# Three buffers for turned probabilities, first page copies and last-layer weights moved, in a four-layer kernel with paged attention

## The chip, the cores and the metric

One core of a Trainium2 chip runs the whole program. The metric is the device time of one execution in microseconds (us), the median of the runs. The engines are TensorE (PE; its weight loads are listed apart as PEld), VectorE (DVE), ScalarE (ACT), GpSimd (POOL) and SyncE (SP), which here only issues DMAs. Each engine runs its own list of instructions in the order written and waits on semaphores.

## The reference

Four layers are added one after another to `x`, 8 rows (batches) of 128 tokens by 512 channels, in float32:

```python
x = x + L0(x)      # weight re-quantised to a codebook, plus a low-rank part
x = x + L1(x)      # dense layer, bias, and a low-rank adapter chosen per row
x = x + L2(x)      # attention: 32 query heads, 8 key/value heads of 128;
                   # 512 cached keys in 16 pages of 32, chosen by a block table, and 128 new ones
x = x + L3(x)      # x @ W.T + b + coeff * (x @ (2*mask - 1)), one 512x512 int32 mask per row
```

In L2 the queries and keys are normalised and rotated, `probs = softmax(where(valid, q k^T, -1e30))`, and the result is `(probs @ v) @ Wo.T`.

## The kernel before

Every product of two float32 operands is made of three passes of fp32r matmuls over a high part (rounded) and a low part (the rest): high by high, low by high, high by low (`passes`). So each operand has a copy ending in `H`, which mostly ACT writes, and one ending in `L`, which mostly DVE writes after it.

**Stages.** A setup block (L0's weight, sines), then a dense block (`dense`, L0 and L1), then `attention` (L2), then `last_layer` (L3). A block ends when every engine has come to its end; the next one starts on all engines together. In the dense block SP also loads the first nine chunks of the attention's weights (`wr<-in_wall`), which POOL splits into `wH` and `wL`.

**Attention.** There are 64 steps, one for each pair of key/value head `g` and row `b`, and a turn works on four of them at once: turn `n` of an engine does the scores and the softmax of step `n`, begins step `m = n + 1` (projections, rotation, keys), ends step `n - 1` (probabilities turned and multiplied by the values), and puts step `n - 2` through the output weights. `steps` gives the turns: -1, 0, 1, then a loop of two turns a pass up to 61, then 62 to 65 with parts missing. The order in a turn is written by hand for each engine, and an engine that comes to a wait holds up all that stands behind it.

- Ending a step takes five blocks `j` of 128 keys. `turn_probs(j)` is four transposes on PE into the PSUM tile `turned[BANK[j]]` (L536). `prob_part(j)` on ACT copies them to `ptH` (L332), on DVE makes `ptL` (L408). `times_values(j)` on PE multiplies both by the values into `p_o` (three matmuls, L60). `ptH` and `ptL` have two buffers each, so ACT waits for product `j - 2`.
- Beginning a step: `project_kv`, `project_q` (12 matmuls each into `p_q`), DVE's `q_w`, `q_w`, `q_u` (L475 to L479), POOL's sum `q_u` (L303), then `turn_queries` on PE (L595), `qH` on ACT (L388), `qL` on DVE (L408), and `score(0)` of the next turn. `turn_new_keys` (L586) stands between.
- `late` is the mask of keys that are not valid, a function of the row alone: ACT computes it (L369) in the middle of the turn before, in one of two buffers, and DVE's `masked_max` (L430) subtracts it.
- SP: `copy_pages` gathers the 16 pages of a step in DRAM (`gathered`, a ring of four) by 16 DMAs (L197) whose page numbers are read into registers; `load_pages` waits for them and brings them in as `k_raw` and `v_raw` (L206, L208); `load_weights` brings one weight chunk per turn (L215). In the attention block SP first issues a weight chunk, then the copies of three steps, then the loads of two steps.

**Last layer.** `w3` (1 MB, loaded during the attention by a DMA of its own) is split into `w3H` and `w3L` by ACT (L744) and DVE (L779) before the rows start. For each row: a mask of 1 MB is loaded (SP), turned into signs by ACT (L739), and PE does 12 matmuls into `pO` and 8 into `pS`.

Of the kernel before, what the change touches and what calls it, by code (L numbers as in the profile page):

```python
# [70 lines left out]

def attention(nc, acc, xTs, qA, qB, kA, kB, ident, key_no, late_from, pages, wH, wL, wr, wall, kv_cache,
              w3, w3T, w3_in):
# [7 lines left out]
    with ctx:  # L81
# [13 lines left out]
        gathered = nc.dram_tensor("gathered", [RING, 2, NPAGE * PAGE * P], FP32).ap()  # L95
# [20 lines left out]
        late = [sbuf(f"late{i}", [P, 2, HALF]) for i in range(2)]  # L116
# [6 lines left out]
        ptH = [sbuf(f"ptH{i}", [P, R * P], F32R) for i in range(2)]  # L123
        ptL = [sbuf(f"ptL{i}", [P, R * P], F32R) for i in range(2)]
# [35 lines left out]
        pages_copied = [sem(f"pages_copied{i}") for i in range(RING)]  # L160
# [26 lines left out]
        def _(sp):  # L187
            heads_of_pages = kv_cache.rearrange("n g a e -> (n g) a e")

            def copy_pages(m, slot):  # L190

                b, g = m % B, m // B
                _, numbers = nc.values_load_multi_w_load_instructions(
                    pages[0:1, bass.ds(b * NPAGE, NPAGE)], engines=(mybir.EngineType.SP,), min_val=0,
                    max_val=PAGES - 1, skip_runtime_bounds_check_because="they were clamped to the cache on the chip")
                for j in range(NPAGE):
                    sp.dma_start(gathered[slot, :, j * PAGE * P:(j + 1) * PAGE * P].rearrange("a (r e) -> r a e", r=16),  # L197
                                 heads_of_pages[bass.ds(numbers[j] * G + g, 1), :, :].rearrange(
                                     "o a (r e) -> r (o a) e", r=16)).then_inc(pages_copied[slot], 16)
# [116 lines left out]
        def _(act):  # L316
# [7 lines left out]
            def turn(n, p, outs, ends, works, begins):  # L324
# [3 lines left out]
                def prob_part(s, parity, j):  # L328
# [18 lines left out]
                if ends:  # L347
                    prob_part(n - 1, q, 0)
                    prob_part(n - 1, q, 1)
# [16 lines left out]
                if begins:  # L366

                    hold(act, act_passed, row_max_ok, n * R)
                    A.activation(late[q][:, :, :], key_no[:, :, :], ACT.Relu, bias=late_from[:, bass.ds(m % B, 1)],  # L369
                                 scale=HUGE).then_inc(late_ok, 1)  # L370
                if works:
                    soft(2)
                if ends:
                    prob_part(n - 1, q, 2)
                if works:
                    soft(3)
                if ends:
                    prob_part(n - 1, q, 3)
                    prob_part(n - 1, q, 4)
# [23 lines left out]
        def _(dve):  # L403
# [11 lines left out]
            def turn(n, p, outs, ends, works, begins):  # L415
# [3 lines left out]
                def prob_part(s, parity, j):  # L419

                    dve.wait_ge(pt_hi, s * JT + j + 1)
                    t = (parity + j) % 2
                    rest(ptL[t][:, :], turned[BANK[j]][:, :], ptH[t][:, :]
                         ).then_inc(pt_lo, 1)

                def masked_max(h):

                    s = scores[h % 2][:, :, 0:HALF]
                    hold(dve, dve_passed, scored, n * R + h + 1)
                    V.tensor_tensor_reduce(out=s, in0=s, in1=late[p][:, :, :], scale=1.0, scalar=LOWEST,  # L430
                                           op0=ALU.subtract, op1=ALU.max, accum_out=row_max[:, h:h + 1]
                                           ).then_inc(row_max_ok, 1)
# [15 lines left out]
                if ends:  # L448
                    prob_part(n - 1, q, 0)
# [10 lines left out]
                if ends:  # L460
                    prob_part(n - 1, q, 1)
                if works:
                    inverse(1)
                if ends:
                    prob_part(n - 1, q, 2)
# [17 lines left out]
                if ends:  # L483
                    prob_part(n - 1, q, 3)
                    prob_part(n - 1, q, 4)
# [20 lines left out]
        def _(pe):  # L506
            def turn(n, p, outs, ends, works, begins):
# [32 lines left out]
                def times_values(j):  # L540
# [5 lines left out]
                    t = (q + j) % 2  # L546
# [91 lines left out]
def last_layer(nc, acc, ident, coeffs, minus_one, mask, w3, w3_in, bias3, out):  # L638
# [3 lines left out]
    with ctx:  # L642
# [6 lines left out]
        def sem(name):  # L649
            return ctx.enter_context(nc.semaphore(name))  # L650

        w3H = sbuf("w3H", [P, C, D], F32R)
        w3L = sbuf("w3L", [P, C, D], F32R)
# [13 lines left out]
        w3_hi, w3_lo, row_ok, signs_ok, row_bias_ok = (sem(x) for x in (  # L667
            "w3_hi", "w3_lo", "row_ok", "signs_ok", "row_bias_ok"))
# [54 lines left out]
        def _(act):  # L723
# [19 lines left out]
            act.wait_ge(w3_in, 16)  # L743
            A.copy(w3H[:, :, :], w3[:, :, :]).then_inc(w3_hi, 1)  # L744
# [14 lines left out]
        def _(dve):  # L759
# [18 lines left out]
            dve.wait_ge(w3_hi, 1)  # L778
            V.tensor_tensor(w3L[:, :, :], w3[:, :, :], w3H[:, :, :].bitcast(FP32), ALU.subtract).then_inc(w3_lo, 1)  # L779
# [4 lines left out]
        def _(pe):  # L784
# [22 lines left out]
            pe.wait_ge(w3_lo, 1)  # L807
# [3 lines left out]
def program(nc, x, xT, seqlens, adapter, table, coeff, mask, codebook, w0, scale_log, loraA, loraBT,  # L811
            w1T, bias1, a1T, b1, scaling, wall, wqn, wkn, kv_cache, w3T, bias3, invf, out):
# [25 lines left out]
    with outer:  # L838
# [12 lines left out]
        w3 = sbuf(outer, "w3", [P, C, D])  # L851
        w3_in = semaphore(outer, "w3_in")
# [8 lines left out]
        with prep:  # L861
            c1 = prep
            w0TH = sbuf(c1, "w0TH", [P, C, D], F32R)
# [17 lines left out]
            with setup:  # L881
# [5 lines left out]
                QB = w3  # L887
# [197 lines left out]
            with dense:  # L1085
                c = dense
                w1r = w3
# [20 lines left out]
                (small_steps, table_steps, neg_ok) = counted(c, "small_steps", "table_steps", "neg_ok")  # L1108
# [29 lines left out]
                def _(sp):  # L1138
# [9 lines left out]
                    sp.wait_ge(w1_in, 64)  # L1148

# [78 lines left out]
                def _(dve):  # L1228
# [38 lines left out]
                    do(V.tensor_scalar(pages[:, :], pgf[:, 1, :], 0.0, float(PAGES - 1), ALU.max, ALU.min))  # L1267
# [42 lines left out]
                def _(pe):  # L1310
# [53 lines left out]
                  kv_cache, w3, w3T, w3_in)  # L1364
        weights.close()
        last_layer(nc, acc, ident, coeffs, minus_one, mask, w3, w3_in, bias3, out)
# [62 lines left out]
```

## Time and profile before

| | |
|---|---|
| median of 3 runs | 1363.32 us (1363.14 to 1363.93) |
| the profiled execution | 1362.13 us, of which its span is 1360.3 us |
| busy | PE 91%, PEld 78%, DVE 72%, POOL 66%, ACT 58% of the span |
| mean granted clock of TensorE | 0.978 of full speed |
| setup, dense block | to about 60 us, to 139.98 us |
| attention | 139.98 to 1310.03 us; score(0) of turn 0 starts at 187.24 us |
| steady turns | score(0) of one turn at 221.57 us, of the 28th after it at 706.74 us: 17.33 us each |
| last layer | from 1310.03 us |

A line of the timeline gives the start of an instruction in us, its length, the engine and the line of the kernel, output and inputs, how many were merged (x4), and in brackets how long its engine was idle before it and who released it. A share of busy time covers stages with different limits, so what matters is which wait ends last at each place.

### The profile page before, as it was taken

What the parts mean: (1) busy time and instruction counts of PE and PEld (TensorE: products, weight loads), DVE (VectorE), ACT (ScalarE), POOL (GpSimd) and SP (SyncE); (2) the same over time, 40 slices, a digit from 0 to 9 for tenths busy, and PEclk for the clock granted to TensorE, in tenths of its full rate; (3) what the DMA queues carried; (4) which work ended last, traced back from release to release, by engine and by line L of the source; (5) the groups of instructions that cost most, each with busy time, mean ns of one, the idle gap of its engine ahead of it and who ended that gap; (6) DMA issues with size and microseconds to landing.
All of it is one profiled execution on the core that took longest, in us unless ns stands there. A gap on an engine that the chain in (4) does not pass through costs nothing. (4 is left out here: it accounts for less than half of the span.)

```text
span 1360.3 us, 31156 instructions
## 1 busy us (share of the span) xinstructions
PE 1232.7 (91%) x6992; PEld 1055.8 (78%) x6992; DVE 981.8 (72%) x2203; ACT 790.7 (58%) x1625; POOL 897.0 (66%) x1289
## 2 busy tenths in 40 slices
PE   2299239999999999999999999999999999999978
PEld 0178238888888888888888888888888888888757
DVE  7567137777777777777777777777777777777733
ACT  3142126666666666666666666666666666666544
POOL 5685137777777777777777777777777777777511
PEclk9999669999999999999999999999999999999999
DMA  4130133333333333333333333333333333332035
GB/s 167 39 93 10 41 89 108 83 80 81 76 78 76 77 77 80 80 80 80 80 80 80 80 80 80 81 80 80 80 81 80 80 80 81 80 80 56 1 120 198
DMA packets 235192, 110.04 MB, mean 81 GB/s; under 512 B 152609, under 2 KB 218402, under 8 KB 234786
## 3 DMA queue, kind: packets, MB, share of 16 engines
q1 hardware_dynamic: 235170, 109.78, 31.4%
q8 instruction: 9, 0.15, 0.0%
q14 instruction: 13, 0.11, 0.0%
HBM read 107.60 MB, written 35.65 MB: 105 GB/s over the span
## 5 line engine op out<-in xcount | busy, mean ns | idle before, releaser
L339 ACT ACTIVATE prob<-scores,bias,q_inv 128x640 f32<-128x640 f32 x256 | 226.5, 885 | 303.0 <-DVE bias L436 303.0
L408 DVE TENSOR_TENSOR ptL<-turned,ptH 128x512 fp32r<-128x512 f32 x320 | 221.0, 691 | 128.4 <-ACT ptH L332 128.3
L430 DVE CUSTOM_DVE_ANT_0 scores<-scores,late 128x640 f32<-128x640 f32 x256 | 211.6, 827 | 36.7 <-PE scores L60 36.7
L256 POOL TENSOR_SCALAR prob<-prob,den_inv 128x640 f32<-128x640 f32 x256 | 205.7, 804 | 19.3 <-DVE den_inv L441 19.3
L332 ACT CAST ptH<-turned 128x512 fp32r<-128x512 f32 x320 | 179.8, 584 | 61.8 <-PE turned L536 57.0
L60 PE MATMUL scores<-kH,qH 128*128 128x320 f32 x512 | 164.9, 322 | 36.7 <-DVE qL L408 34.9
L536 PE MATMUL turned<-ident,prob 128*128 128x128 f32 x1280 | 192.3, 273 | 0.0
L60 PE MATMUL p_q<-wH,xH 128*128 (+1 forms) x512 | 179.8, 351 | 2.8 <-DVE xL L408 2.3
L536 PEld LDWEIGHTS turned<-ident,prob 128*128 128x128 f32 x1280 | 160.2, 141 | 26.8
L60 PE MATMUL p_q<-wH,xL 128*128 (+1 forms) x512 | 174.5, 341 | 0.0
L60 PE MATMUL p_q<-wL,xH 128*128 (+1 forms) x512 | 173.8, 339 | 0.0
L60 PE MATMUL p_o<-ptH,vH 128*128 128x512 f32 x320 | 149.1, 466 | 13.9 <-DVE ptL L408 13.5
L60 PE MATMUL scores<-kH,qL 128*128 128x320 f32 x512 | 158.8, 310 | 0.0
L60 PE MATMUL scores<-kL,qH 128*128 128x320 f32 x512 | 158.6, 310 | 0.0
L60 PEld LDWEIGHTS scores<-kH,qH 128*128 128x128 f32 x512 | 96.7, 189 | 57.3 <-DVE qL L408 35.7
L309 POOL TENSOR_SCALAR q_mean<-q_sums 128x4 f32<-128x4 f32 x64 | 12.3, 193 | 187.3 <-DVE q_sums L496 187.3
L303 POOL TENSOR_TENSOR q_u<-q_u,q_w 128x512 f32<-128x512 f32 x64 | 82.1, 1283 | 75.7 <-DVE q_u L479 75.7
L60 PE MATMUL p_o<-ptH,vL 128*128 128x512 f32 x320 | 126.6, 396 | 0.0
L60 PE MATMUL p_o<-ptL,vH 128*128 128x512 f32 x320 | 126.3, 395 | 0.0
L60 PEld LDWEIGHTS p_q<-wH,xH 128*128 128x128 f32 x512 | 98.5, 192 | 11.6 <-DVE xL L408 2.5
L60 PEld LDWEIGHTS p_q<-wL,xH 128*128 128x128 f32 x512 | 98.4, 192 | 10.5
L60 PEld LDWEIGHTS p_q<-wH,xL 128*128 128x128 f32 x512 | 98.6, 192 | 8.0
(215 smaller groups left out, 2982.8 us busy)
## 6 DMA issues: line engine op xcount, KB each, us to landing
gathered<-in_kv_cache SPq DMA_DIRECT2D x1024, 32.0 KB, 2.1
wr<-in_wall SPq DMA_DIRECT2D x71, 320.0 KB, 3.2
k_raw<-gathered SPq DMA_DIRECT2D x64, 256.0 KB, 3.6
v_raw<-gathered SPq DMA_DIRECT2D x64, 256.0 KB, 3.9
raw_mask<-in_mask SPq DMA_DIRECT2D x8, 1024.0 KB, 5.5
acc<-in_x SPq DMA_DIRECT2D x1, 2048.0 KB, 10.4
xTs<-in_xT SPq DMA_DIRECT2D x1, 2048.0 KB, 14.8
out<-y SPq DMA_DIRECT2D x8, 256.0 KB, 2.2
```

What stands on the lines that cost most here:

```text
L60: return nc.tensor.matmul(o, l, r, start=start, stop=stop)
L256: done = Gp.tensor_scalar(prob[p][:, h, :], prob[p][:, h, :], den_inv[p][:, h:h + 1], 1.0, ALU.mult, ALU.mult)
L303: Gp.tensor_tensor(q_u[:, :, :], q_u[:, :, :], q_w[:, :, :], ALU.add).then_inc(q_ready, 1)
L309: Gp.tensor_scalar(q_mean[:, :], q_sums[:, :], 1.0, P * EPS, ALU.mult, ALU.add).then_inc(q_mean_ok, 1)
L332: A.copy(ptH[(parity + j) % 2][:, :], turned[BANK[j]][:, :]).then_inc(pt_hi, 1)
L339: A.activation(prob[p][:, h, :].rearrange("p (a k) -> p a k", a=2), scores[h % 2][:, :, 0:HALF], ACT.Exp, bias=bias[p][:, h:h + 1], scale= ...
L408: return V.tensor_tensor(o, full, high.bitcast(FP32), ALU.subtract)
L430: V.tensor_tensor_reduce(out=s, in0=s, in1=late[p][:, :, :], scale=1.0, scalar=LOWEST, op0=ALU.subtract, op1=ALU.max, accum_out=row_max[:, ...
L536: last = nc.tensor.transpose(turned[BANK[j]][:, h * P:(h + 1) * P], prob[buffer][:, h, j * P:(j + 1) * P], ident[:, :])
```

## The change

1. **Turned probabilities.** `ptH` and `ptL` get a third buffer, block `j` uses buffer `j % 3`, and ACT's copy of block `j` waits for product `j - 3` only (counted over the steps: `j - 1` or `j - 2` in its semaphore). On PE, blocks 3 and 4 are turned one product earlier.
2. **Mask of late keys.** To have room, `late` has one buffer, and ACT computes it at the end of its turn, after all four `masked_max` of the turn.
3. **First page copies.** The 48 copies of steps 0 to 2 are issued by SP at the end of the dense block, after the nine weight chunks and a wait for the clamped page table. In the attention block SP starts with the loads of steps 0 and 1; the weight chunk comes third.
4. **Last layer's weights.** `w3` goes through the same chunks as the attention's weights, behind head 7: the chunks 64 to 70, which were repeats of the first ones before. The DMA of `w3`, ACT's `w3H` and DVE's `w3L` in the last layer are gone. `page_copier` holds `copy_pages` as it was. The tile that setup and dense block shared with `w3` is now `spare`.

```diff
+def page_copier(nc, sp, pages, kv_cache, gathered, pages_copied):
...
-        late = [sbuf(f"late{i}", [P, 2, HALF]) for i in range(2)]
+        late = sbuf("late", [P, 2, HALF])
...
-        ptH = [sbuf(f"ptH{i}", [P, R * P], F32R) for i in range(2)]
-        ptL = [sbuf(f"ptL{i}", [P, R * P], F32R) for i in range(2)]
+        ptH = [sbuf(f"ptH{i}", [P, R * P], F32R) for i in range(3)]
+        ptL = [sbuf(f"ptL{i}", [P, R * P], F32R) for i in range(3)]
...
-                sp.dma_start(wr[:, :], wall[bass.ds(m % (G * CHUNKS), 1), :, :].rearrange("o p n -> (o p) n")
+                sp.dma_start(wr[:, :], wall[bass.ds(m, 1), :, :].rearrange("o p n -> (o p) n")
...
-            load_weights(LEAD)
-            for m in range(3):
-                copy_pages(m, m)
             load_pages(0, 0, 0, 1)
             load_pages(1, 1, 1, 1)
+            load_weights(LEAD)
             turn(0, 0)
-            sp.dma_start(w3[:, :, :], w3T).then_inc(w3_in, 16)
...
                     act.wait_ge(prob_turned, s * JT + j + 1)
-                    wait(act, pv_done, s * JT + j - 1)
-                    A.copy(ptH[(parity + j) % 2][:, :], turned[BANK[j]][:, :]).then_inc(pt_hi, 1)
+                    wait(act, pv_done, s * JT + (j - 1 if j < 2 else j - 2))
+                    A.copy(ptH[j % 3][:, :], turned[BANK[j]][:, :]).then_inc(pt_hi, 1)
...
-                if begins:
-
-                    hold(act, act_passed, row_max_ok, n * R)
-                    A.activation(late[q][:, :, :], key_no[:, :, :], ACT.Relu, bias=late_from[:, bass.ds(m % B, 1)],
-                                 scale=HUGE).then_inc(late_ok, 1)
...
                     A.copy(oH[:, :], p_o[:, :]).then_inc(o_hi, 1)
+                if begins:
+
+                    wait(act, row_max_ok, m * R)
+                    A.activation(late[:, :, :], key_no[:, :, :], ACT.Relu, bias=late_from[:, bass.ds(m % B, 1)],
+                                 scale=HUGE).then_inc(late_ok, 1)
...
                 if ends:
+                    turn_probs(n - 1, q, 3)
                     times_values(1)
-                    turn_probs(n - 1, q, 3)
+                    turn_probs(n - 1, q, 4)
                     times_values(2)
-                    turn_probs(n - 1, q, 4)
...
-            act.wait_ge(w3_in, 16)
-            A.copy(w3H[:, :, :], w3[:, :, :]).then_inc(w3_hi, 1)
...
                     sp.wait_ge(w1_in, 64)
+                    sp.wait_ge(pages_ok, 1)
+                    copy_pages = page_copier(nc, sp, pages, kv_cache, gathered, pages_copied)
+                    for m in range(3):
+                        copy_pages(m, m)
```

PE's own order in a looped turn, from the end of `project_q` on, before. `p_o` rows are a product with the values, `turned<-ident,prob` a block turned, `scores<-ident,k_rot` the new keys turned:

```order
L60 MATMUL p_o<-ptH,vH 128x512
L60 MATMUL p_o<-ptH,vL 128x512
L60 MATMUL p_o<-ptL,vH 128x512
L536 MATMUL turned<-ident,prob 128x128 x4
L542 REGISTER_ALU
L60 MATMUL p_o<-ptH,vH 128x512
L60 MATMUL p_o<-ptH,vL 128x512
L60 MATMUL p_o<-ptL,vH 128x512
L536 MATMUL turned<-ident,prob 128x128 x4
L585 REGISTER_ALU
L586 MATMUL scores<-ident,k_rot 128x128
```

And of the changed kernel, at the same place:

```order
L536 MATMUL turned<-ident,prob 128x128 x4
L60 MATMUL p_o<-ptH,vH 128x512
L60 MATMUL p_o<-ptH,vL 128x512
L60 MATMUL p_o<-ptL,vH 128x512
L534 REGISTER_ALU
L536 MATMUL turned<-ident,prob 128x128 x4
L60 MATMUL p_o<-ptH,vH 128x512
L60 MATMUL p_o<-ptH,vL 128x512
L60 MATMUL p_o<-ptL,vH 128x512
L585 REGISTER_ALU
L586 MATMUL scores<-ident,k_rot 128x128
```

Each of the two blocks moved up past one product of three matmuls; between block 4 and the new keys there is now a product.

ACT's order in the same turn, before: the weight chunk, the mask of late keys, and the third exponential of the turn.

```order
L365 ISA
L365 COPY wH<-wr 128x640
L369 ISA
L369 ACTIVATE late<-key_no,late_from 128x640
L336 REGISTER_ALU
L339 ACTIVATE prob,den<-scores,bias,q_inv 128x640
```

And at the end of ACT's turn in the changed kernel, up to the first copy (`xH`) of the next turn:

```order
L385 CAST qH<-turned 128x512
L388 ACTIVATE p_q<-p_q 128x512
L390 REGISTER_ALU
L392 CAST oH<-p_o 128x512
L396 ISA
L396 ACTIVATE late<-key_no,late_from 128x640
L324 ISA
L324 COPY xH<-xTs 128x512
```

`late` stands behind `oH` and ahead of `xH`, and before the first `masked_max` that reads it.

SP across the border of dense block and attention, before (the two branches are the border; the copies go on for 48 DMAs):

```order
L1147 DMA wr<-in_wall 128x640 x9
L1085 UNCONDITIONAL_BRANCH
L186 UNCONDITIONAL_BRANCH
L215 DMA wr<-in_wall 128x640
L193 TENSOR_LOAD pages
L197 ISA
L197 DMA gathered<-in_kv_cache 16x2x256
```

And in the changed kernel the end of the 48 copies, and what follows the border:

```order
L83 DMA gathered<-in_kv_cache 16x2x256
L1080 UNCONDITIONAL_BRANCH
L202 UNCONDITIONAL_BRANCH
L211 DMA k_raw<-gathered 128x16x32
L213 DMA v_raw<-gathered 128x4x128
L211 DMA k_raw<-gathered 128x16x32
L213 DMA v_raw<-gathered 128x4x128
L220 DMA wr<-in_wall 128x640
L79 TENSOR_LOAD pages
```

The copies now lie ahead of the border, the loads behind it, and the weight chunk behind the loads.

## Rows read from the trace of the kernel before

**Rows 1.** PE's waits, whole span: who waited for whom, us in total, times, longest

```profile
PE scores L60 <- DVE qL L408: 34.9, 1, 34.9
PE p_o L60 <- DVE ptL L408: 13.5, 66, 1.9
```

**Rows 2.** Timeline of SP, dense block and start of the attention

```profile
65.15 37.13 SPq L1147 DMA_DIRECT2D wr<-in_wall  x9
...
139.98 0.33 SPq L215 DMA_DIRECT2D wr<-in_wall  x1
141.76 38.75 SPq L197 DMA_DIRECT2D gathered<-in_kv_cache  x48
```

**Rows 3.** Timeline of ACT, end of the dense block and turn -1

```profile
139.13 0.58 ACT L1204 COPY xTs<-pX 128x512 f32<-128x512 f32 x1
...
185.45 0.62 ACT L384 CAST kH<-k_raw 128x512 fp32r<-128x512 f32 x1 [39.56 <-DMA v_raw<-gathered]
```

**Rows 4.** Timeline of PE, turn -1 to turn 0

```profile
151.68 0.66 PE L595 MATMUL turned<-ident,q_u 128*128 128x128 f32 x4 [2.68 <-POOL q_u L303]
187.24 0.63 PE L60 MATMUL scores<-kH,qH 128*128 128x320 f32 x1 [34.91 <-DVE qL L408]
```

**Rows 5.** Busy time and granted clock (PEclk) of two stretches

```profile
147.00:152.00 5.00, 2.32 (x12) 1.61 (x11) 1.35 (x3) 0.00 (x0) 2.21 (x4) 0.99 0.15 41
152.00:187.00 35.00, 0.34 (x4) 0.10 (x1) 0.90 (x3) 1.55 (x4) 0.00 (x0) 0.53 0.28 64
```

**Rows 6.** Timeline of PE in a steady turn, after project_q

```profile
701.54 0.40 PE L60 MATMUL p_o<-ptH,vH 128*128 128x512 f32 x1
...
702.25 0.60 PE L536 MATMUL turned<-ident,prob 128*128 128x128 f32 x4
...
703.38 0.60 PE L536 MATMUL turned<-ident,prob 128*128 128x128 f32 x4
703.81 0.27 PE L586 MATMUL scores<-ident,k_rot 128*128 128x128 f32 x1
704.25 0.50 PE L60 MATMUL p_o<-ptH,vH 128*128 128x512 f32 x1 [0.16 <-DVE ptL L408]
...
705.05 0.60 PE L595 MATMUL turned<-ident,q_u 128*128 128x128 f32 x4
...
706.74 0.41 PE L60 MATMUL scores<-kH,qH 128*128 128x320 f32 x1
```

**Rows 7.** Timeline of DVE, same turn

```profile
702.51 0.68 DVE L479 TENSOR_TENSOR q_u<-p_q,qA 128x512 f32<-128x512 f32 x1
...
703.50 0.69 DVE L408 TENSOR_TENSOR ptL<-turned,ptH 128x512 fp32r<-128x512 f32 x1 [0.24 <-ACT ptH L332]
...
708.20 0.83 DVE L430 CUSTOM_DVE_ANT_0 scores<-scores,late 128x640 f32<-128x640 f32 x1
```

**Rows 8.** Timeline of ACT, same turn and the next

```profile
702.88 0.59 ACT L332 CAST ptH<-turned 128x512 fp32r<-128x512 f32 x1 [0.35 <-PE turned L536]
...
706.69 0.59 ACT L395 CAST oH<-p_o 128x512 fp32r<-128x512 f32 x1
...
714.86 0.83 ACT L369 ACTIVATE late<-key_no,late_from 128x640 f32<-128x640 f32 x1
```

**Rows 9.** Timeline of POOL, same turn

```profile
703.37 1.27 POOL L303 TENSOR_TENSOR q_u<-q_u,q_w 128x512 f32<-128x512 f32 x1 [1.11 <-DVE q_u L479]
```

**Rows 10.** SP's waits, whole span

```profile
SPq L56 <- POOL wL L298: 25.0, 44, 0.8
```

**Rows 11.** Timeline of ACT, turn 64 and the last layer's first rows

```profile
1299.42 0.59 ACT L332 CAST ptH<-turned 128x512 fp32r<-128x512 f32 x1 [4.76 <-PE p_o L60]
...
1315.21 2.00 ACT L739 ACTIVATE signs<-raw_mask,minus_one 128x2048 fp32r<-128x2048 int32 x1 [1.75 <-DMA raw_mask<-in_mask]
...
1321.48 2.01 ACT L739 ACTIVATE signs<-raw_mask,minus_one 128x2048 fp32r<-128x2048 int32 x1 [3.28 <-DMA raw_mask<-in_mask]
```

**Rows 12.** Chain that ended last, in order of time, last layer

```profile
1324.73 1.81 PE pS L60 x8
```

More of the change, by code:

```diff
@@ L69, in passes, with copy_pages @@
     return done
+def page_copier(nc, sp, pages, kv_cache, gathered, pages_copied):
+    heads_of_pages = kv_cache.rearrange("n g a e -> (n g) a e")
+    def copy_pages(m, slot):
+        b, g = m % B, m // B
+        _, numbers = nc.values_load_multi_w_load_instructions(
+            pages[0:1, bass.ds(b * NPAGE, NPAGE)], engines=(mybir.EngineType.SP,), min_val=0,
+            max_val=PAGES - 1, skip_runtime_bounds_check_because="they were clamped to the cache on the chip")
+        for j in range(NPAGE):
+            sp.dma_start(gathered[slot, :, j * PAGE * P:(j + 1) * PAGE * P].rearrange("a (r e) -> r a e", r=16),
+                         heads_of_pages[bass.ds(numbers[j] * G + g, 1), :, :].rearrange(
+                             "o a (r e) -> r (o a) e", r=16)).then_inc(pages_copied[slot], 16)
+    return copy_pages
 def attention(nc, acc, xTs, qA, qB, kA, kB, ident, key_no, late_from, pages, wH, wL, wr, wall, kv_cache,
-              w3, w3T, w3_in):
+              gathered, pages_copied):
     ctx = ExitStack()
@@ L159, in attention @@
         kv_in = [sem("kv_in0"), sem("kv_in1")]
-        pages_copied = [sem(f"pages_copied{i}") for i in range(RING)]
         def hold(engine, passed, semaphore, value):
@@ L187, in _ @@
         def _(sp):
[L188 to L199, printed above, removed]
+            copy_pages = page_copier(nc, sp, pages, kv_cache, gathered, pages_copied)
             def load_pages(m, p, slot, times):
@@ L417, in turn, with prob_part @@
                 m = n + 1
-                def prob_part(s, parity, j):
+                def prob_part(s, j):
                     dve.wait_ge(pt_hi, s * JT + j + 1)
-                    t = (parity + j) % 2
-                    rest(ptL[t][:, :], turned[BANK[j]][:, :], ptH[t][:, :]
-                         ).then_inc(pt_lo, 1)
+                    rest(ptL[j % 3][:, :], turned[BANK[j]][:, :], ptH[j % 3][:, :]).then_inc(pt_lo, 1)
                 def masked_max(h):
@@ L429, in masked_max @@
                     hold(dve, dve_passed, scored, n * R + h + 1)
-                    V.tensor_tensor_reduce(out=s, in0=s, in1=late[p][:, :, :], scale=1.0, scalar=LOWEST,
+                    V.tensor_tensor_reduce(out=s, in0=s, in1=late[:, :, :], scale=1.0, scalar=LOWEST,
                                            op0=ALU.subtract, op1=ALU.max, accum_out=row_max[:, h:h + 1]
@@ L635, in _, with last_layer @@
             steps(pe, turn)
-def last_layer(nc, acc, ident, coeffs, minus_one, mask, w3, w3_in, bias3, out):
+def last_layer(nc, acc, ident, coeffs, minus_one, mask, wH, wL, bias3, out):
     ctx = ExitStack()
@@ L650, in sem @@
             return ctx.enter_context(nc.semaphore(name))
-        w3H = sbuf("w3H", [P, C, D], F32R)
-        w3L = sbuf("w3L", [P, C, D], F32R)
+        w3H = wH[:, 0:C * D].rearrange("p (c n) -> p c n", c=C)
+        w3L = wL[:, 0:C * D].rearrange("p (c n) -> p c n", c=C)
         bi3 = sbuf("bi3", [P, D])
@@ L666, in last_layer @@
         bias_in, mask_in = sem("bias_in"), [sem("mask_in0"), sem("mask_in1")]
-        w3_hi, w3_lo, row_ok, signs_ok, row_bias_ok = (sem(x) for x in (
-            "w3_hi", "w3_lo", "row_ok", "signs_ok", "row_bias_ok"))
+        row_ok, signs_ok, row_bias_ok = (sem(x) for x in ("row_ok", "signs_ok", "row_bias_ok"))
         row_turned, t_hi, t_lo, o_done, s_done, part_ok, y_ok = (sem(x) for x in (
@@ L806, in _ @@
             turn_row(0, 0)
-            pe.wait_ge(w3_lo, 1)
             all_rows(pe, turn)
 def program(nc, x, xT, seqlens, adapter, table, coeff, mask, codebook, w0, scale_log, loraA, loraBT,
-            w1T, bias1, a1T, b1, scaling, wall, wqn, wkn, kv_cache, w3T, bias3, invf, out):
+            w1T, bias1, a1T, b1, scaling, wall, wqn, wkn, kv_cache, bias3, invf, out):
     outer = ExitStack()
@@ L850, in program @@
         minus_one = sbuf(outer, "minus_one", [P, 1])
-        w3 = sbuf(outer, "w3", [P, C, D])
-        w3_in = semaphore(outer, "w3_in")
+        gathered = nc.dram_tensor("gathered", [RING, 2, NPAGE * PAGE * P], FP32).ap()
+        pages_copied = [semaphore(outer, f"pages_copied{i}") for i in range(RING)]
         weights = ExitStack()
@@ L862, in program @@
             c1 = prep
+            spare = sbuf(c1, "spare", [P, C, D])
             w0TH = sbuf(c1, "w0TH", [P, C, D], F32R)
@@ L1363, in program @@
         attention(nc, acc, xTs, qA, qB, kA, kB, ident, key_no, late_from, pages, wH, wL, wr0, wall,
-                  kv_cache, w3, w3T, w3_in)
+                  kv_cache, gathered, pages_copied)
+        last_layer(nc, acc, ident, coeffs, minus_one, mask, wH, wL, bias3, out)
         weights.close()
-        last_layer(nc, acc, ident, coeffs, minus_one, mask, w3, w3_in, bias3, out)
 def kernel(**inputs):
```

42 lines of the change are left out of this document (22 added, 20 removed).

## The prediction

> **What bounds the kernel now.** I read PE's waits first. Two matter: one wait of 34.9 us for the low part of the queries, and 66 short ones, 13.5 us in all, before products with the values [rows 1]. Everything else on PE is small against its 91% busy share, so a gain can come from these two places and from the border into the last layer; elsewhere PE is the bound and only fewer or cheaper PE instructions would help, which the change does not bring.
>
> The long wait: turn -1 has turned its queries at 151.68, and score(0) of turn 0 starts at 187.24 [rows 4]. Followed back, DVE's qL waits for ACT's copy of the cached keys, which waited 39.56 us for the DMA of v_raw and started at 185.45 [rows 3]. That load stood behind 48 page copies that SP issued one by one from 141.76 for 38.75 us [rows 2], about 0.8 us each with the reading of the page numbers. So the start of the attention is bound by SP's issue, not by bytes.
>
> The short waits: in a steady turn block 3 is turned at 702.25, its ptL is made on DVE at 703.50, and product 3 starts at 704.25 [rows 6, 7]. PE does one product, block 4 and the new keys in that time, and that is not enough.
>
> **The page copies.** SP's ninth weight chunk is issued by 65.15 + 37.13 = 102.28 [rows 2]; its wait for the clamped page table is then long satisfied, since DVE makes it at the start of the block. From the end of the weight chunk's issue (139.98 + 0.33 = 140.31) to the first copy it took 1.45 us, and the copies 38.75. So SP comes to its end at 102.28 + 1.45 + 38.75 = 142.48. ACT ends the dense block at 139.71 now, and the next block starts 0.27 later [rows 2, 3]. The cover is therefore not whole: the border moves from 139.98 to about 142.75, and these 2.8 us are paid by all engines. What is late next is the chain of turn -1: its queries turned come 151.68 + 0.66 - 139.98 = 12.36 us after the border. Then qH, qL and the first pass: from a turned block of queries to score(0) a steady turn takes 706.74 - 705.05 - 0.60 = 1.09 [rows 4, 6]. The key load needs 185.45 - 180.51 = 4.9 us from SP's first free moment to ACT [rows 2, 3] and is there long before 12.36. Score(0) starts at 142.75 + 12.36 + 1.09 = 156.2 instead of 187.24: **31.0 us**. The weight chunk now stands behind four loads, but ACT wants it in turn 0 only, over 20 us after the border. Bounds: were the copies issued a fifth slower beside the dense block, 8 us less; were they free, 2.8 more.
>
> The clock comes in here. In the stretch in which PE turned the queries the granted clock was 0.99; in the 35 us of waiting it was 0.53, and the first pass of score(0) took 0.63 us against 0.41 in a steady turn [rows 4 to 6]. After the change PE stands still for 1.1 us only before score(0). I add 0.6 us: the score itself is shorter by an estimated 0.8 us (six passes) at the higher level (2.4 against 1.2 GHz), but the first maximum then soon waits for POOL's q_inv. Bounds 0 and 1.5. The Trainium skill says (TensorE: Matmul & The Clock Gate, "HAM oscillation") that idle gaps of TensorE bring its clock down and that work between them at half speed is the price. By that rule the border, where PE now idles longer, could not get worse than it is, since turn -1 starts at the low level already.
>
> **Blocks turned ahead.** From the start of product 1 to product 3 PE now takes 704.25 - 701.54 = 2.71 us [rows 6]. The pieces: product and block turned 702.25 - 701.54 = 0.71 and 703.38 - 702.25 = 1.13 for block, switch back and product together; the new keys 0.11 to 0.19. In the new order (block 3, product 1, block 4, product 2, new keys) the same work takes 1.13 + 1.13 + 0.11 to 0.19 = 2.37 to 2.45: one more switch between transposes and products, about 0.08, is in it. Can ptL be there? DVE is busy with q_u to 703.19, an inverse of 0.07 follows, so ptL of block 3 starts at 703.18 or so instead of 703.50; ACT's copy, which came at 702.88 after waiting 0.35 for PE, can start at 702.53 and end at 703.12 [rows 7, 8]. From ptL's start to the product it is 704.25 - 703.50 = 0.75, so product 3 can start at 703.93, 2.39 after the end of project_q. PE's order and DVE come out level, and the gain is 0.26 to 0.34; I take 0.30. Next in line is the sum q_u of POOL: 703.37 + 1.27 = 704.64 [rows 9], with 0.05 for the signal 704.69, against queries turned at 703.95 + 0.80 = 704.75 [rows 6]. It is just early enough. What follows (qH, qL, score(0)) hangs on the queries turned and moves with them. 62 looped or near-looped turns (1 to 62) by 0.30: **18.6 us**. Lower bound: minus 62 x 0.08 = -5, if a wait stays where it is and only the switch is added; upper 21.
>
> The third buffer by itself buys little in steady turns: ACT waits there for PE's blocks, not for products. In turn 64 it does: ACT's copy waited 4.76 us for product 0 [rows 11]. With the buffer free the copy comes some 1.4 us earlier, and the last products follow closer: **1.0 us** as an estimate, bounds 0 and 1.5.
>
> **The mask of late keys.** ACT's oH starts at 706.69; late takes 0.83 and would end at about 708.0, and the first maximum starts at 708.20 [rows 7, 8]. So it is hidden by 0.15 us behind DVE's own work (qL, sums, oL): cost nothing. Without that cover DVE waits, and behind it the first exponential; PE needs that one only for score(2), four products' lengths later. xH moves back by 0.8 and is needed after the first maximum only. The third exponential gains nothing, since it waits for its bias anyway.
>
> **SP in steady turns** waited 25.0 us in 44 turns for POOL's wL [rows 10], 0.57 a turn of 17.33: its own work is about 16.8 to 17.0 a turn. PE's new turn is 17.03. SP keeps up, barely, and its loads run a whole turn ahead of use.
>
> **Last layer.** With w3H and w3L gone, product rows can start 3 us earlier. But signs of row 0 are done at 1315.21 + 2.00 and those of row 1 at 1321.48 + 2.01 = 1323.49, both after waiting for the mask's DMA, whose issue is not moved; the sign products of row 1 start at 1324.73 [rows 11, 12]. The gain ends there: 1324.73 - 1323.53 = **1.2 us**. After that PE is the bound again. The weights arrive in chunks that were loaded and split anyway; they cost nothing. Bounds 0 (PE at its lower clock from the stops) and 1.5. The DMA of w3 that falls away hid behind turn 0.
>
> **Sum.** 31.0 + 0.6 + 18.6 + 1.0 + 1.2 = 52.4. The profiled execution took 1362.1, which gives 1309.7; the median of the runs lies 1.2 above it, so a median near 1310.5. I say 1310.
>
> **The rivals.**
> - *No gain in the steady turns* (chance 0.15). DVE or POOL holds product 3 or the queries where they are. For it: DVE's q_u chain, PE's own order and POOL's sum lie within 0.1 us of each other. Against it: each of them, worked out, comes earlier than now. Time: 1310 + 18.6 = 1329; with half the gain, 1319.
> - *SP decides* (0.08). If a turn of SP is over 17.03, or its copies in the dense block are a fifth slower, loads fall behind by the difference each turn. The turn's lead of the loads pays for much of it. Time 1312 to 1320.
> - *More than forecast* (0.09): the border waits less, the clock stays high through turns 0 and 1, and the turn drops by 0.34. Time 1301 to 1304.
> - *The one-buffer mask holds the turn* (0.02), the case on the other side. DVE waits for late behind oH, oH for product 4, so maximum, bias, exponential and score(2) would form a ring through the turn. It begins to cost DVE when late ends 0.15 us later than worked out, and decides the sign when it adds (52.4 / 62) = 0.85 us to a turn's 17.33: then 1363, and slower beyond. Against it: PE has three groups of other work between score(0) and score(2).
> - *As forecast* (0.66), own range 1305 to 1315.
>
> **The numbers.** The time is that of the forecast, 1310. The range 1303 to 1324 takes in the forecast, most of the case of more, SP's case and half of the case of no gain in steady turns. About 0.2% is what a measurement of this kernel can tell from no change. Faster by more than that: 0.97; within it: 0.01; slower: 0.02.
>
> **What would show it.** SP's last copy issued at about 142.5 and the attention starting at 142.8, with no wait of over 3 us on PE before score(0) at 156; steady turns of 17.0 with the wait before product 3 gone or under 0.1; the first maximum not waiting for late; signs of row 1 still started by the DMA, and pS of row 1 right behind them. I am wrong if a turn stays at 17.3, if the copies take longer than 39 us beside the dense block, or if the border waits for them to land.

## The result and the profile after

| | before | after |
|---|---|---|
| median of the runs beside each other | 1363.62 us (1363.14 to 1367.18, 4 runs) | 1328.37 us (1327.51 to 1329.55, 4 runs) |
| ratio | | 0.9737, 95% interval 0.9718 to 0.9755 |
| profiled execution, its span | 1362.1, 1360.3 us | 1329.55, 1327.7 us |

The change brings 35 us of the 52 that were forecast, and 1328 lies outside the range of 1303 to 1324. The span fell by 32.6 us: 29.9 up to score(0) of turn 0 (187.24 to 157.33), 2.0 from there to the end of the attention (1122.8 to 1120.8), 0.7 in the last layer (50.3 to 49.6). The forecast had 31.0 + 0.6, then 18.6 + 1.0, then 1.2.

PE's waits of the changed kernel, whole span, columns as in [rows 1]:

```profile
PE p_o L60 <- DVE ptL L410: 2.3, 2, 1.9
...
PE scores L60 <- DVE qL L410: 1.0, 1, 1.0
```

Both waits that the prediction read in [rows 1] seem to be gone: 34.9 us became 1.0, and of the 66 short waits two are listed. (The list has no wait under 0.15 us; in every second turn one of 0.13 us is left before product 3, as the next part shows.) Whoever stops here must wonder why the steady turns gained nothing. The page of the profile shows it twice, in POOL's normalisation, which had 804 ns as its mean before, and in TensorE's weight loads for the turned blocks (their waits of 21.7 us, 61 times, have no counterpart before):

```profile
L258 POOL TENSOR_SCALAR prob<-prob,den_inv 128x640 f32<-128x640 f32 x256 | 231.9, 906 | 39.8 <-DVE den_inv L441 39.8
...
L536 PEld LDWEIGHTS turned<-ident,prob 128*128 128x128 f32 x1280 | 155.0, 141 | 40.5 <-issue 21.7
```

**The start.** SP of the changed kernel (start, duration), which answers to [rows 2]:

```profile
65.20 36.16 SPq L1143 DMA_DIRECT2D wr<-in_wall  x9
102.85 39.05 SPq L83 DMA_DIRECT2D gathered<-in_kv_cache  x48
144.28 0.39 SPq L211 DMA_DIRECT2D k_raw<-gathered  x1
```

and PE at the start of the attention, against [rows 4]:

```profile
155.28 1.05 PE L595 MATMUL turned<-ident,q_u 128*128 128x128 f32 x4 [2.53 <-POOL q_u L305]
157.33 0.63 PE L60 MATMUL scores<-kH,qH 128*128 128x320 f32 x1 [1.00 <-DVE qL L410]
```

The copies took 39.05 us beside the dense stage, 38.75 before, and SP was done at 141.90. The border came at 144.28 all the same, since the dense stage itself ended later in this execution (ACT's last copy of it ran to 143.43 + 0.58 = 144.01); the last section shows why. From the border to score(0) it is 13.05 us. Its first pass takes 0.63 us as before, and the five behind it 0.47, where a steady turn has 0.41 and 0.31.

**A steady turn.** PE turns the queries (L595) at these times, with block 0 (L536) and the first score behind them in the first two turns; each line has start and duration:

```profile
673.91 0.66 PE L595 MATMUL turned<-ident,q_u 128*128 128x128 f32 x4
...
675.22 0.65 PE L536 MATMUL turned<-ident,prob 128*128 128x128 f32 x4
675.91 0.41 PE L60 MATMUL scores<-kH,qH 128*128 128x320 f32 x1
...
691.54 0.60 PE L595 MATMUL turned<-ident,q_u 128*128 128x128 f32 x4
...
692.75 0.65 PE L536 MATMUL turned<-ident,prob 128*128 128x128 f32 x4
693.23 0.41 PE L60 MATMUL scores<-kH,qH 128*128 128x320 f32 x1
...
708.56 0.66 PE L595 MATMUL turned<-ident,q_u 128*128 128x128 f32 x4
...
726.20 0.60 PE L595 MATMUL turned<-ident,q_u 128*128 128x128 f32 x4
```

The intervals are 17.63, 17.02, 17.64. Before, they were 17.32 to 17.36. Every second turn is as short as the prediction worked out, 17.03; the others lose what these gain, and the mean over turns 3 to 60 is 17.320 against 17.325. In the slow turn the first score starts 2.00 us behind the queries, in the fast one 1.69. POOL and DVE between them, first the slow turn's:

```profile
672.56 1.30 POOL L305 TENSOR_TENSOR q_u<-q_u,q_w 128x512 f32<-128x512 f32 x1 [1.13 <-DVE q_u L479]
673.84 1.25 POOL L258 TENSOR_SCALAR prob<-prob,den_inv 128x640 f32<-128x640 f32 x1
...
684.40 0.80 POOL L258 TENSOR_SCALAR prob<-prob,den_inv 128x640 f32<-128x640 f32 x1
```

```profile
673.73 0.68 DVE L410 TENSOR_TENSOR kL<-k_raw,kH 128x512 fp32r<-128x512 f32 x1
674.33 0.28 DVE L410 TENSOR_TENSOR kL<-scores,kH 128x128 fp32r<-128x128 f32 x1
...
684.58 0.63 DVE L436 SCALAR_TENSOR_TENSOR bias<-row_max,q_inv 128x1 f32<-128x1 f32 x1
...
701.89 0.18 DVE L436 SCALAR_TENSOR_TENSOR bias<-row_max,q_inv 128x1 f32<-128x1 f32 x1
```

DVE subtracts the cached keys from 673.73; POOL's last normalisation is issued at 673.84, beside it, and takes 1.25 us instead of 0.79. It ends at 675.09, and block 0 of the next step, the last work of PE's pass, starts at 675.22. That holds in both turns (1.23 at 691.38), but in the slow one the branch of PE's loop of two turns follows, and score(0) starts 0.69 us behind the block instead of 0.48. Half a turn later the late score pays again: the third bias, one number per partition, comes 0.18 us after POOL has begun to normalise and takes 0.63 us instead of 0.16 to 0.18. Behind it stand the maximum, q_w, q_u and ptL of block 3, so that product 3 is late again, 0.40 us behind the new keys; in the other turn it is 0.09:

```profile
690.33 0.27 PE L586 MATMUL scores<-ident,k_rot 128*128 128x128 f32 x1
690.73 0.50 PE L60 MATMUL p_o<-ptH,vH 128*128 128x512 f32 x1
...
707.65 0.27 PE L586 MATMUL scores<-ident,k_rot 128*128 128x128 f32 x1
707.74 0.49 PE L60 MATMUL p_o<-ptH,vH 128*128 128x512 f32 x1
```

The Trainium skill (SBUF — State Buffer, "SBUF: two separate sides") says that VectorE, when both of its inputs are in SBUF, and GpSimd share one pair of ports as an exclusive lock, and that the second of them blocks for the whole instruction. The rows agree: the cached keys' subtraction and the bias read SBUF twice; the new keys' subtraction reads PSUM once and keeps its 0.28 us.

**The last layer.** The chain that ended last in the changed kernel, against [rows 11, 12]:

```profile
1278.16 6.55 DMA raw_mask<-in_mask
...
1284.73 2.01 ACT signs L738
...
1292.10 1.82 PE pS L60 x8
```

### The profile page after: what moved, and what is told of

It is laid out like the page before. It is cut to its first block and busy times, and to the rows that moved or that the text cites. A ratio compares the mean times of both kernels' runs of the same rounds, so it can differ in the third digit from the quotient of the medians.

```text
span 1327.7 us, 31091 instructions
## 1 busy us (share of the span) xinstructions
PE 1238.0 (93%) x6992; PEld 1042.9 (79%) x6992; DVE 989.0 (74%) x2202; ACT 782.4 (59%) x1624; POOL 923.2 (70%) x1289
## 5 line engine op out<-in xcount | busy, mean ns | idle before, releaser
L410 DVE TENSOR_TENSOR ptL<-turned,ptH 128x512 fp32r<-128x512 f32 x320 | 217.0, 687 | 91.5 <-ACT ptH L334 88.6
L258 POOL TENSOR_SCALAR prob<-prob,den_inv 128x640 f32<-128x640 f32 x256 | 231.9, 906 | 39.8 <-DVE den_inv L441 39.8
L536 PE MATMUL turned<-ident,prob 128*128 128x128 f32 x1280 | 195.8, 276 | 0.3 <-DVE ptL L410 0.2
L536 PEld LDWEIGHTS turned<-ident,prob 128*128 128x128 f32 x1280 | 155.0, 141 | 40.5 <-issue 21.7
L334 ACT CAST ptH<-turned 128x512 fp32r<-128x512 f32 x320 | 176.2, 583 | 15.7 <-PE turned L536 15.7
L60 PE MATMUL p_o<-ptH,vH 128*128 128x512 f32 x320 | 154.2, 482 | 6.3 <-DVE ptL L410 2.3
L60 PEld LDWEIGHTS scores<-kH,qL 128*128 128x128 f32 x512 | 96.9, 189 | 8.1
```

Of the source, the lines that this page charges most:

```text
L60: return nc.tensor.matmul(o, l, r, start=start, stop=stop)
L258: done = Gp.tensor_scalar(prob[p][:, h, :], prob[p][:, h, :], den_inv[p][:, h:h + 1], 1.0, ALU.mult, ALU.mult)
L334: A.copy(ptH[j % 3][:, :], turned[BANK[j]][:, :]).then_inc(pt_hi, 1)
L410: return V.tensor_tensor(o, full, high.bitcast(FP32), ALU.subtract)
L536: last = nc.tensor.transpose(turned[BANK[j]][:, h * P:(h + 1) * P], prob[buffer][:, h, j * P:(j + 1) * P], ident[:, :])
```

## The experiments

Each kernel ran with the kernel before on the same chip. Three batches; the medians of before were 1362.77, 1363.78 and 1363.87 us.

**Copies alone.** The kernel before with the page copies in the dense stage and nothing else of the change:

```
+ sp.wait_ge(pages_ok, 1)
+ for m in range(3):
+     copy_pages(m, m)          # behind the ninth weight chunk, dense stage
```

> The kernel before with only the third part of the change: 48 page copies at the end of the dense block, the first weight chunk behind the page loads. If the whole of the measured gain is the start of the attention, this is 1332 to 1334 us (29.9 us of the trace, or up to 31), the attention starts at about 142.8 us, and its steady turns stay at 17.32. If the other parts bring a share of the gain that the trace hides, it stays above 1336.

Measured: 1332.46 us (1331.56 to 1334.56), ratio 0.9779 (0.9763 to 0.9796), turns of 17.33. The copies bring 30.3 us by themselves; the rest of the change brings some 4 to 5.

**The old order of PE.** The changed kernel with blocks 3 and 4 turned behind products 1 and 2 again:

```
- turn_probs(n - 1, q, 3)
  times_values(1)
- turn_probs(n - 1, q, 4)
+ turn_probs(n - 1, q, 3)
  times_values(2)
+ turn_probs(n - 1, q, 4)
```

> The changed kernel with blocks 3 and 4 turned behind their products, as before; three buffers, one mask and the rest of the change stay. If the order alone makes the alternation, turns are even at 17.32 to 17.33 with the wait before product 3 back, and the time is 1328 to 1330 us; if the single mask or the third buffer costs something that the new order hides, it is slower, 1332 or more; if they brought something, below 1326.

Measured: 1330.9 us (1329.41 to 1333.19), ratio 0.9772 (0.9755 to 0.9788). All steady turns are 17.31 to 17.35 again, PE waits 12.7 us in 66 times for ptL, and nothing alternates:

```profile
673.96 0.60 PE L595 MATMUL turned<-ident,q_u 128*128 128x128 f32 x4
...
691.28 0.60 PE L595 MATMUL turned<-ident,q_u 128*128 128x128 f32 x4
```

So the order of PE makes both the fast turns and the slow ones. By the medians it is worth some 2.5 us as it stands, but the two profiled executions have the same span (1327.6 and 1327.7 us) and nearly the same mean turn, so no trace shows where these 2.5 us would be. The third buffer, the single mask and the chunks come to 1.6 us over the copies alone, with ranges that overlap.

**Swap on DVE.** The changed kernel with the low part of the new keys (from PSUM) ahead of that of the cached keys (from SBUF), which comes 0.3 us later by it:

```
+ dve.wait_ge(k_hi, m + 1)
+ rest(kL[:, CACHE:KEYS], scores[0][:, 0, 0:P], kH[:, CACHE:KEYS]).then_inc(k_lo, 1)
  dve.wait_ge(cache_hi, m + 1)
  rest(kL[:, 0:CACHE], k_raw[q][:, :], kH[:, 0:CACHE]).then_inc(cache_lo, 1)
- dve.wait_ge(k_hi, m + 1)
- rest(kL[:, CACHE:KEYS], scores[0][:, 0, 0:P], kH[:, CACHE:KEYS]).then_inc(k_lo, 1)
```

> The changed kernel with two neighbouring DVE instructions of a turn exchanged: the low part of the new keys (reads PSUM) ahead of the low part of the cached keys (reads and writes SBUF only). Theory one (POOL's last normalise stands behind that DVE instruction, 1.24 us instead of 0.79, so PE's block 0 waits, the loop's branch is laid bare every second turn, and the late turn sends DVE's third bias behind POOL's normalise): all of it goes, all turns take 17.02, and the time is about 1310 us. Theory two (PE's own order, with one more switch, or the mask at ACT's end holds the turn at 17.32 on average): no change, 1327 to 1330. Theory three (only the branch matters, the third bias still collides): 17.17 a turn, 1319.

Measured: 1315.16 us (1314.37 to 1317.22), ratio 0.9656 (0.964 to 0.9672). Two lines in another order bring 13 us. POOL, DVE and PE of this kernel:

```profile
666.56 0.79 POOL L258 TENSOR_SCALAR prob<-prob,den_inv 128x640 f32<-128x640 f32 x1
```

```profile
666.52 0.29 DVE L410 TENSOR_TENSOR kL<-scores,kH 128x128 fp32r<-128x128 f32 x1
666.73 1.16 DVE L410 TENSOR_TENSOR kL<-k_raw,kH 128x512 fp32r<-128x512 f32 x1
```

```profile
666.63 0.66 PE L595 MATMUL turned<-ident,q_u 128*128 128x128 f32 x4
...
668.37 0.41 PE L60 MATMUL scores<-kH,qH 128*128 128x320 f32 x1
...
683.76 0.66 PE L595 MATMUL turned<-ident,q_u 128*128 128x128 f32 x4
...
700.82 0.66 PE L595 MATMUL turned<-ident,q_u 128*128 128x128 f32 x4
```

POOL is now first and takes 0.79 us; DVE's subtraction comes second and takes 1.16 instead of 0.68, where nobody waits for it. The score follows the queries by 1.74 us in every turn, no third bias of a steady turn is over 0.25, and the turns are 17.13 and 17.06, mean 17.098. (17.320 - 17.098) x 62 = 13.8 us, of which the runs show 13.2. Theory one had the cause right, but its 17.02 a turn and 1310 us were not reached; what holds the turn at 17.10 is taken up below.

**The loop's branch.** The changed kernel with four turns in a pass of PE's loop:

```
- steps(pe, turn)
+ turn(-1), turn(0), turn(1) written out
+ with pe.Fori(0, (STEPS - 4) // 4) as i:
+     for r in range(4):
+         turn(i * 4 + (r + 2), r % 2, True, True, True, True)
+ turn(STEPS - 2) to turn(STEPS + 1) written out
```

> The changed kernel with PE's loop of two turns a pass written as four turns a pass; nothing else. Theory one: only the turn behind a branch is late, so one turn in four takes 17.63 and three 17.02, which is 15 slow turns less: 1328.4 - 15 x 0.61 = 1319 us. Theory two, or that the alternation is that of the two buffers (odd and even steps) and not of the branch: unchanged, every second turn at 17.63, 1327 to 1330.

Measured: 1321.58 us (1320.47 to 1322.75), ratio 0.9695 (0.9679 to 0.9711).

```profile
669.12 0.66 PE L595 MATMUL turned<-ident,q_u 128*128 128x128 f32 x4
...
686.76 0.60 PE L595 MATMUL turned<-ident,q_u 128*128 128x128 f32 x4
...
703.77 0.66 PE L595 MATMUL turned<-ident,q_u 128*128 128x128 f32 x4
...
720.92 0.66 PE L595 MATMUL turned<-ident,q_u 128*128 128x128 f32 x4
...
737.99 0.66 PE L595 MATMUL turned<-ident,q_u 128*128 128x128 f32 x4
```

One slow turn in four (17.64, then 17.01, 17.15, 17.07), although the normalisation takes 911 ns on average, as in the changed kernel (906). Where no branch follows, score(0) starts 1.74 us behind the queries, just as with the swap, where no block is held; where it follows, 2.02. So the held block costs something only where the branch stands behind it. The branch itself is long on PE: in the changed kernel its 30 passes take 76 to 238 ns, 208 as the median, where the same branch takes 45 to 56 ns on ACT, DVE and POOL. The time missed the expected 1319 by 2.6 us, since the turns without a branch take 17.01 to 17.15 and not 17.02 each.

**Both edits,** in the second batch, with the swap alone once more:

> The changed kernel with both edits: the low part of the new keys ahead of that of the cached keys on DVE, and four turns per pass of PE's loop. Theory one (the normalisation held by DVE's subtraction is the cause, and the loop's branch only passes its wait on): with the subtraction moved the branch has nothing to pass on, turns stay at 17.05 to 17.14 and the time is that of the swap alone, 1313 to 1316. Theory two (the branch costs something by itself too, some 0.05 to 0.1 us at each pass): half of the branches fall away, the time is 1311 to 1313. Theory three (the two edits act on different waits and add up, 13 and 7 us): 1308.

> The kernel with the low part of the new keys ahead of that of the cached keys again, as the measure for the kernel with both edits: 1314 to 1317.

Measured: 1314.42 us (1313.51 to 1315.32), ratio 0.9637 (0.9616 to 0.9659), and 1315.92 (1314.46 to 1316.7), ratio 0.9646 (0.9625 to 0.9667). Turns of both alternate between 17.06 and 17.15, means 17.102 and 17.106. The gains don't add: without the held block the branch has nothing to pass on. Theory three is out. The two can't be told apart, and each beats both kernels of the study.

**The swap in the kernel before:**

> The kernel before with the same swap of the two subtractions on DVE and nothing else. Theory one (the subtraction only hurts once blocks turned ahead bring it beside POOL's last normalisation, which ran 0.79 us there before): no change, 1361 to 1364, turns 17.33. Rival (the swap is a gain of its own, whatever the order of PE): 1350 or less.

Measured: 1363.02 us (1361.81 to 1366.86), ratio 1.0002 (0.9988 to 1.0016). The swap is worth nothing without the new order: there POOL's normalisation took 0.79 us and DVE's subtraction, issued 0.6 us later, 0.72.

**Copies back.** The changed kernel with the copies issued in the attention, behind the weight chunk:

> The changed kernel with the 48 page copies issued in the attention again, behind the weight chunk. If the parts add up, it loses the 30 us that the copies brought alone: 1358 to 1361. If the rest of the change rests on the early start (loads that run further ahead), it is slower than the kernel before, over 1364. If the copies cost something beside the dense stage that this takes back, it is faster than 1357.

Measured: 1362.05 us (1358.15 to 1364.38, 10 runs), ratio 0.9978 (0.9963 to 0.9992). The median is 1 us above what additive parts give. Its runs form two groups, 1358.2 to 1359.2 and 1361.7 to 1364.4, and the next experiment is about such groups.

**POOL's long instruction in pieces.** The low part of the dense weights, 4.59 us in one instruction, in four:

```
- nc.gpsimd.tensor_tensor(w1L[:, :, :], w1r[:, :, :], w1H[:, :, :], ...)
+ for i in range(C):
+     nc.gpsimd.tensor_tensor(w1L[:, i, :], w1r[:, i, :], w1H[:, i, :], ...)
```

> The kernel before with POOL's low part of the dense weights (4.59 us in one instruction) in four pieces. In the kernels profiled so far DVE's xsL of about 74 us either starts 0.7 to 1.3 us ahead of that instruction and takes 0.7 to 1.1 us, or starts beside or behind it and takes 4.8 to 5.1; the dense stage then ends some 4 us later, and the runs of the kernel before spread from 1361 to 1368. Theory (DVE gets nothing done until POOL's one instruction ends): with pieces DVE comes in between them, the stretch costs at most 1.5 us, every run lies within 2 us, and the median is 1360 to 1362.5. Rival (the two engines share the time whatever the length of an instruction): the spread stays as it is, median 1363.

> The changed kernel with the swap on DVE and the pieces on POOL. By the theory the border is set by SP's last copy in every run, 1.0 to 1.5 us earlier than in the runs in which DVE was held up: median 1313.5 to 1314.8, spread under 2 us. Rival: 1314 to 1317 as with the swap alone.

Measured: in the kernel before 1362.23 us (1359.08 to 1363.93, 12 runs), ratio 0.9983 (0.9971 to 0.9994); 7 of the 17 runs of the kernel before in this batch took 1365.87 or more, and none of these 12. The upper group is gone, as the theory has it, though the spread is 4.9 us and not 2, so the rest of it has another cause. In the profile of this run DVE came first again at 73.51; the xsL behind it, issued beside POOL, took 1.72 us where it took 3.00 before. In the changed kernel with the swap: 1316.37 us (1314.98 to 1316.74), ratio 0.9651 (0.9634 to 0.9668), no gain. There SP's copies end the stage, so its own end has a cover.

**Only block 3 ahead,** block 4 behind product 2, with the swap:

> The changed kernel with the swap on DVE, but only block 3 turned ahead of its product, block 4 behind product 2 as before. If the whole gain of a turn comes from an early ptL of block 3 (product 3 was the one that waited), turns are 17.05 to 17.15 or one switch of 0.08 shorter, 17.0: 1310 to 1316. If block 4 turned late makes product 4 wait for its ptL, the turn is at 17.2 to 17.33 and the time 1320 to 1330.

Measured: 1319.62 us (1318.56 to 1320.5), ratio 0.9672 (0.9655 to 0.9689), turns of 17.05 and 17.25. It is between the two expectations. Product 4 starts 0.68 us behind the queries instead of 0.41, since its ptL ends at 668.45:

```profile
667.76 0.69 DVE L410 TENSOR_TENSOR ptL<-turned,ptH 128x512 fp32r<-128x512 f32 x1 [0.79 <-ACT ptH L334]
```

```profile
667.83 0.65 PE L595 MATMUL turned<-ident,q_u 128*128 128x128 f32 x4
668.51 0.50 PE L60 MATMUL p_o<-ptH,vH 128*128 128x512 f32 x1
```

Most of the gain comes with block 3; block 4 ahead is worth the other 3 us (1319.62 against 1316.37 of the kernel with the swap and the pieces beside it).

## Why the prediction was wrong

**The page copies (31.0 us): right in mechanism and size.** 29.9 in the profile, 30.3 by the copies alone. SP was done at 141.9 instead of 142.48, and the copies were hardly slower. The border lay 1.5 us later than forecast, and score(0) 0.4 us nearer to it. In the sum itself a slip of 0.4 us changes nothing: 1309.7 + 1.2 is 1310.9, not 1310.5.

**The clock (0.6 us): not there.** Score(0) was still longer by half than in a steady turn (0.63 and 0.47 us a pass). The prediction counted only the stop right before it, which is 1.0 us; PE also stood still for 2.53 us before the queries, as it had for 2.68 before the change [rows 4]. The queries took 1.05 us instead of 0.66, and the granted clock from 157.30 to 160.00 was 0.50, the level of 1.2 GHz. That turn -1 starts at this level is so in both kernels: 0.54 from 140.00 to 144.00 before, 0.62 from 144.30 to 148.00 after. In the four traces of the changed kernel with the swap and both blocks ahead, the first pass takes 0.41 to 0.42 us; what makes the difference is open.

**Blocks turned ahead (18.6 us): the step that failed.** PE's own order was worked out rightly: with ptL in time, product 3 starts 2.35 us after the end of project_q (665.81 - 663.46, with the swap), against 2.71 before. What failed is the sentence "What follows (qH, qL, score(0)) hangs on the queries turned and moves with them". Score(0) also hangs on block 0, which PE turns before it, and this on POOL's last normalisation. The prediction named POOL's sum q_u as next in line (704.64 against 704.75, [rows 6, 9]) but did not follow POOL one instruction further. In the kernel before, POOL and DVE stood like this:

```profile
704.63 0.79 POOL L256 TENSOR_SCALAR prob<-prob,den_inv 128x640 f32<-128x640 f32 x1
```

```profile
705.24 0.72 DVE L408 TENSOR_TENSOR kL<-k_raw,kH 128x512 fp32r<-128x512 f32 x1
705.88 0.28 DVE L408 TENSOR_TENSOR kL<-scores,kH 128x128 fp32r<-128x128 f32 x1
```

The normalisation had 0.6 us of it behind it when DVE's subtraction of the cached keys began. Taking 0.3 us from DVE's and PE's side while POOL's q_u stays where it is brings the two together: POOL's is then issued behind DVE's, and is held 0.45 us. The branch turned this into 0.31 us in every second turn (score(0) 2.00 instead of 1.69 behind the queries), and the late score into a further 0.30 at the third bias. 0.61 against 2 x 0.30: the sum vanished, by the accident of sizes. The swap shows the first link, the loop of four turns the branch, the old order that both come from the new one. The bias was not changed by itself; that it goes with the late score is seen in every run (0.60 in the slow turn of the four, never over 0.25 in the steady turns with the swap).

The rival "no gain in the steady turns" gave 1329, and that is the result. In part this is luck: it had product 3 or the queries held where they were, while in fact half of the turns gained 0.3 us and half lost it, through block 0. It was argued against on arrival times only, so it got 0.15.

**Also in this term: POOL's sum.** With the swap the first link is gone and the turn is 17.10 instead of 17.03. (The 17.02 of the changed kernel and of the loop of four is no undisturbed turn: it only stands behind a slow one, and with the swap no steady turn is under 17.04.) 0.07 x 62 is 4.3 us, and the traces show most of it at the place where the prediction called POOL's sum q_u "just early enough". It held the sum against the start of the transposes, 704.69 against 704.75. But PE loads the queries as weights ahead of the transposes, 0.23 us ahead in the kernel before (704.82 against 705.05), so the sum was due at 704.52 and came too late. The load in the kernel before, and with the swap:

```profile
704.82 0.59 PEld L595 LDWEIGHTS turned<-ident,q_u 128*128 128x128 f32 x4
```

```profile
666.63 0.42 PEld L595 LDWEIGHTS turned<-ident,q_u 128*128 128x128 f32 x4 [0.29 <-POOL q_u L305]
```

Such a wait stands in 62 turns with the swap, in 62 of the changed kernel and in 3 before. The load now starts with the transposes, which take 0.66 us instead of 0.60, and score(0) comes 1.74 us behind the queries instead of 1.69. In every second turn product 3 is late by another 0.08 us (0.17 instead of 0.09 behind the new keys); what alternates there stayed open. No run moved POOL's sum by itself, so this part is read from the traces alone.

**Turn 64 (1.0 us): 0.5.** From the last queries turned to the end of the attention it takes 32.85 us instead of 33.36.

**The late mask (nothing): right in the time, wrong in the cover.** The first maximum does wait for late: it starts 0.83 us after oL (676.50 to 677.33, with late from 676.08 to 676.92) where it was 0.62 before (707.58 to 708.20), so the 0.15 us of cover were not there. It costs nothing because the bias behind the maximum also needs POOL's q_inv, which ends at 678.18, the maximum at 678.22. The old order with the single mask kept its 17.32.

**SP in steady turns: right.** It still waits for POOL's wL, 33.8 us in 45 times, so it keeps up.

**Last layer (1.2 us): 0.7.** I had row 1's signs as the limit. The chain goes through row 0's: its mask took 6.55 us from the issue, and the signs started 6.57 us after the border where they had started 5.18 after it [rows 11]. Row 1's were done at 1290.07, 2 us before their product at 1292.10.

## What to carry to other kernels

When an edit brings one engine's work forward and another's stays, list what each engine does in the next microsecond and look for pairs that now start together: VectorE reading two tensors of SBUF and GpSimd. Let the one go first that somebody waits for, which can be a matter of two lines; and don't stop at the first instruction that arrives in time. Hold an operand of a matmul against the start of its weight load, not of the matmul (here 0.23 us apart). If the intervals between turns of a loop alternate, look for what stands beside the branch.

## What the runs showed of the hardware

**A race of under one microsecond costs four.** DVE (start, duration) in the dense stage of the changed kernel, and POOL beside it:

```profile
69.93 0.69 DVE L1255 TENSOR_TENSOR ys<-pY,acc 128x512 f32<-128x512 f32 x1 [1.71 <-PE pY L60]
...
74.43 4.99 DVE L1233 TENSOR_TENSOR xsL<-xTs,xsH 128x512 fp32r<-128x512 f32 x1 [0.88 <-ACT xsH L1195]
79.35 0.68 DVE L1255 TENSOR_TENSOR ys<-pY,acc 128x512 f32<-128x512 f32 x1
```

```profile
74.34 4.54 POOL L1161 TENSOR_TENSOR w1L<-spare,w1H 128x2048 fp32r<-128x2048 f32 x1
```

In the profiled execution of the kernel before, the same ys came at 69.10, xsL at 73.47 ahead of POOL's 74.73, and took 0.69 us; the next ys stood at 75.47 instead of 79.35. The 0.8 us come from PE: the passes of this product take 0.63 us at first and then 0.39, and the step comes at 68.3 us in the one, at 69.7 in the other. The granted clock of the kernel before goes with it (its column is the one behind POOL's):

```profile
64.40:68.40 4.00, 3.96 (x11) 3.12 (x12) 3.44 (x16) 0.00 (x0) 0.00 (x0) 0.60 0.85 337
68.40:72.40 4.00, 4.00 (x21) 3.24 (x20) 1.85 (x3) 1.31 (x3) 1.30 (x1) 0.97 0.81 263
```

The record of the changed kernel reads 1.00 in both stretches, against the length of its passes, so there I go by the lengths alone. xsL took 4.8 to 5.1 us in four of the ten traces of the first two batches and of the two kernels of the study, with the copies in the dense stage and without them, and 0.7 to 1.1 in the other six. So holding DVE back here isn't the change's doing. It accounts for the late border of the profile after, and for the upper group in the times of the kernel before, which the pieces remove; that group itself was never profiled, and the spread of 4.9 us that is left has no cause found. What sets the moment of the step wasn't found.

**The wait stands in the duration.** A held DVE or POOL instruction shows no idle time before it; its own time grows (0.16 to 0.63, 0.79 to 1.25, 0.69 to 4.99). The list of waits doesn't have it, nor waits under 0.15 us. Compare an instruction's mean with its mean in the kernel before.
